# A four-stage transformer block on one core: experts six slots later, the first and last batch's chains stretched, the middle ones packed

### What does this kernel compute?

```python
x = x + LN(attention(LN(x)))        # 16 heads of 8, ALiBi bias, softmax
x = x + LN(base + LoRA experts(LN(x)))   # gating = softmax(router)
x = x + LN(wkv(LN(LN(x)) ))         # token mixing, scan: den = den*td + k; num = num*td + k*v
gate = LN(x) @ W_gate               # 8 experts, the best 2 kept
y = relu(LN(x) @ W1[e] + b1[e]) @ W2[e] + b2[e]
x = x + LN(mean over e of y * mask)
# 8 batches of 512 rows of 128, float32
```

### What does the change do?

The experts of a batch begin at slot 52 of the batch, not 46, so the list ends six slots later. The chain of the first and of the last batch runs over slots 23.9 to 49.4 (before: 23.9 to 43.9), that of the six between over 26.9 to 41.4. The preparation of batch 3 comes four slots earlier, that of batches 4 to 7 three slots later, with their loads of the stacks of queries and keys. Maxima use four PSUM banks until slot 50, not 44. Three waits are added or replaced where chains may now overlap.

```diff
@@ -54,7 +54,7 @@
 
 SLOTS_OF_BATCH = STEPS
 LAG = 6
-MOE_AT = 46
+MOE_AT = 52
 ROW_RING = 3
 
 PREPARE = [
@@ -62,19 +62,28 @@
     (-12.9, "split_rest"), (-12.6, "split_mid"), (-12.5, "split_low"), (-12.2, "store_parts"), (-6.4, "v_mm"),
     (20.0, "load_skip")]
 CHAIN = [
-    (23.9, "heads_all"), (24.9, "attn_mm"), (25.5, "res_a"), (26.0, "stats_b"), (26.6, "norm_b"), (27.4, "lora_t"),
-    (28.4, "route"), (28.9, "outer"), (29.9, "outer_t"), (30.9, "lora_mm"), (31.3, "stats_bo"), (31.9, "res_b"),
-    (32.4, "stats_c"), (33.4, "norm_c"), (33.9, "wkv_t"), (33.95, "delta"), (34.6, "mix_k"), (34.9, "wkv_k"),
-    (35.2, "mix_v"), (35.9, "wkv_v"), (36.3, "mix_r"), (36.6, "wkv_num"), (36.9, "wkv_r"), (37.5, "wkv_gate"),
-    (38.3, "wkv_mul"), (38.9, "wkv_out"), (39.4, "stats_co"), (40.0, "res_c"), (40.5, "stats_d"), (41.2, "norm_d"),
-    (41.9, "moe_t"), (42.9, "gate"), (43.4, "share"), (43.9, "share_t"),
+    (26.9, "heads_all"), (27.4, "attn_mm"), (27.9, "res_a"), (28.4, "stats_b"), (28.9, "norm_b"), (29.4, "lora_t"),
+    (29.9, "route"), (30.4, "outer"), (30.9, "outer_t"), (31.6, "lora_mm"), (31.9, "stats_bo"), (32.4, "res_b"),
+    (32.9, "stats_c"), (33.9, "norm_c"), (34.6, "wkv_t"), (34.65, "delta"), (34.9, "mix_k"), (35.1, "wkv_k"),
+    (35.4, "mix_v"), (35.6, "wkv_v"), (35.9, "mix_r"), (36.1, "wkv_r"), (36.15, "wkv_num"), (36.6, "wkv_gate"),
+    (37.1, "wkv_mul"), (37.4, "wkv_out"), (37.9, "stats_co"), (38.4, "res_c"), (38.9, "stats_d"), (39.4, "norm_d"),
+    (39.9, "moe_t"), (40.4, "gate"), (40.9, "share"), (41.4, "share_t")]
+
+SPREAD_CHAIN = [
+    (23.9, "heads_all"), (24.9, "attn_mm"), (25.79, "res_a"), (26.38, "stats_b"), (27.09, "norm_b"), (27.9, "lora_t"),
+    (29.4, "route"), (29.8, "outer"), (30.9, "outer_t"), (32.4, "lora_mm"), (32.63, "stats_bo"), (33.34, "res_b"),
+    (33.93, "stats_c"), (35.11, "norm_c"), (35.9, "wkv_t"), (35.95, "delta"), (36.53, "mix_k"), (36.9, "wkv_k"),
+    (37.24, "mix_v"), (37.9, "wkv_v"), (38.53, "mix_r"), (38.89, "wkv_num"), (39.4, "wkv_r"), (39.95, "wkv_gate"),
+    (40.89, "wkv_mul"), (41.4, "wkv_out"), (42.19, "stats_co"), (42.9, "res_c"), (43.75, "stats_d"),
+    (44.93, "norm_d"), (45.9, "moe_t"), (47.9, "gate"), (48.65, "share"), (49.4, "share_t")]
+SUMS = [
     (MOE_AT + 16.36, "expert_sum"), (MOE_AT + 17.1, "yt"), (MOE_AT + 17.4, "stats_do"), (MOE_AT + 17.9, "res_d")]
 STACK_DMAS = 2 * len(SLOTS)
 STACKS_AT, STACKS_EVERY, STACKS_EVERY_FIRST = -9.9, 0.4, 0.7
 BUILDS = 2 * PAIRS
 BUILD_BANKS = (2, 3, 6)
 
-WIDE_SLOTS = 44
+WIDE_SLOTS = 50
 BANKS_MAX_WIDE = (0, 1, 4, 5)
 
 
@@ -113,13 +122,18 @@
                 at = -12.55
             if (b, name) == (1, "load_x"):
                 at = -27.5 - base
+            if b == 3 and at < -12.0:
+
+                at -= 4.0
+            if b > 3 and at < -12.0:
+                at += 3.0
             if b > 0 or name != "store_parts":
                 add(base + at, name, b)
-        for at, name in CHAIN:
+        for at, name in (SPREAD_CHAIN if b in (0, BATCH - 1) else CHAIN) + SUMS:
             add(base + at, name, b)
         if b > 0:
             for k in range(STACK_DMAS):
-                add(base + STACKS_AT + (STACKS_EVERY if b > 1 else STACKS_EVERY_FIRST) * k, "stack", b, k)
+                add(base + STACKS_AT + (3.0 if b > 3 else 0.0) + (STACKS_EVERY if b > 1 else STACKS_EVERY_FIRST) * k, "stack", b, k)
         for g in range(GROUPS):
             add(base + HG * g + 4.19, "max_t", b, g)
             add(base + HG * g + LAG + 4.92, "head_out", b, g)
@@ -494,6 +508,8 @@
 
             def store_shares(b):
                 sp.wait_ge(S["misc_free"], use("share_t", b) + 1)
+                if b >= 2:
+                    sp.wait_ge(S["x_share_s"], at(b - 1, 0, EXPERTS))
                 sp.dma_start(shares[b % 2], share_t[:]).then_inc(S["shares_stored"], 16)
 
             def share_row(b, e):
@@ -738,7 +754,8 @@
 
             def shares_copied(b):
                 if b > 0:
-                    act.wait_ge(S["x_share_s"], at(b, 0, EXPERTS))
+                    act.wait_ge(S["y_mm"], at(b - 1, 1, UNITS_E))
+                    act.wait_ge(S["shares_stored"], at(b, 0, 1) * 16)
                 from_misc("share_t", b, share_t[:], src=ps[0:EXPERTS, BANK_MISC, :])
 
             def hidden_block(b, n):
@@ -1128,6 +1145,8 @@
             def attn_bias(b):
                 if b == 0:
                     dve.wait_ge(S["bo_centred_s"], 1)
+                if b > 0:
+                    dve.wait_ge(S["res_c"], at(b, 0, 1))
                 dve.wait_ge(S["misc_ready"], use("attn_mm", b) + 1)
                 dve.tensor_tensor(normed["ao"][:], tiles(misc), bo[:].unsqueeze(1).to_broadcast([P, NT, D]), ALU.add
                                   ).then_inc(S["misc_free"], 1)
```

### Where does the old version spend its time?

The page is one execution under the profiler, slowest core; times in us unless marked ns, Lnnn a source line. Parts: engine busy times, 40 slices in busy tenths (PEclk is TensorE's granted clock), DMA queues, the critical chain, the costliest instruction groups (busy, mean ns, idle before and its releaser), DMA issues.

```text
span 1093.3 us, 13910 instructions
## 1 busy us (share of the span) xinstructions
PE 982.8 (90%) x4174; PEld 362.5 (33%) x4176; DVE 606.2 (55%) x2076; ACT 592.6 (54%) x1148; POOL 481.3 (44%) x871
## 2 busy tenths in 40 slices
PE   6887876678899988999799998999999999989997
PEld 2221122133233332334233332334233333544443
DVE  2587676785576563864576563864677444334100
ACT  4556655555555546565565546565556565534332
POOL 5235545553555355453545345443645363332110
PEclk8999988999999999999999998999999999999998
DMA  2313310211021101211121100201100110110110
GB/s 58 114 43 89 86 34 8 59 37 52 21 65 48 54 21 36 61 30 49 30 62 52 54 21 27 70 30 40 40 20 2 40 40 20 34 44 10 40 48 10
DMA packets 42306, 46.47 MB, mean 43 GB/s; under 512 B 7803, under 2 KB 31598, under 8 KB 40878
## 3 DMA queue, kind: packets, MB, share of 16 engines
q1 hardware_dynamic: 42230, 45.57, 15.0%
HBM read 37.40 MB, written 7.73 MB: 41 GB/s over the span
## 4 chain that ended last, share of the span: by engine, by line
PE 70%; DVE 14%; POOL 5%; ACT 4%; SPq 3%; issue 3%; DMA 0%; POOLq 0%; ACTq 0%; DVEq 0%
PE ps L779 66%; DVE biased L1104 5%; PE ps L790 2%; DVE den L1200 2%; SPq L427 1%; PE ps L904 1%; DVE x_res L1071 1%; ACT normed_a L707 1%; ACT probs L694 1%; DVE normed_do L1071 1%; POOL rstd_c L545 1%; POOL rstd L572 1%; POOL rstd_a L545 1%; DVE stats_c L1061 1%; DVE stats_do L1061 1%
## 5 line engine op out<-in xcount | busy, mean ns | idle before, releaser
L1104 DVE CUSTOM_DVE_ANT_0 biased<-ps,band 128x512 bf16<-128x512 f32 x512 | 329.3, 683 | 248.3 <-PE ps L779 247.5
L602 POOL TENSOR_TENSOR probs<-probs,near 128x128 f32<-128x128 f32 x512 | 248.8, 492 | 352.8 <-ACT probs L694 344.5
L694 ACT ACTIVATE probs<-ps 128x512 f32<-128x512 f32 x512 | 277.8, 597 | 34.9 <-PE ps L779 33.3
L779 PE MATMUL ps<-hidden,w 128*128 128x512 f32 x512 | 281.8, 632 | 0.0
L779 PE MATMUL ps<-x_share,w 128*128 128x512 f32 x512 | 266.9, 603 | 15.7 <-ACT hidden L749 15.4
L749 ACT ACTIVATE hidden<-ps 128x512 f32<-128x512 f32 x256 | 152.7, 596 | 224.0 <-PE ps L779 223.1
L779 PE MATMUL ps<-q_stack,k_stack 62*128 62x512 bf16 x512 | 165.7, 397 | 21.4 <-ACT probs L694 19.7
L779 PE MATMUL ps<-k_stack,q_stack 60*128 60x512 bf16 x512 | 163.1, 395 | 16.4 <-DVE maxima L1104 15.6
L779 PE MATMUL ps<-probs,v_aug 128*9 128x512 f32 x1024 | 141.1, 625 | 2.6 <-POOL probs L602 2.6
L779 PEld LDWEIGHTS ps<-hidden,w 128*128 128x128 f32 x512 | 83.0, 190 | 150.2 <-issue 84.5
L779 PEld LDWEIGHTS ps<-x_share,w 128*128 128x128 f32 x512 | 90.3, 192 | 97.4 <-issue 75.3
(11 more groups left out here) (233 smaller groups left out, 944.0 us busy)
## 6 DMA issues: line engine op xcount, KB each, us to landing
x_row<-shares SPq DMA_DIRECT2D x64, 256.0 KB, 3.5
qk_parts_dram<-qk_parts SPq DMA_DIRECT2D x84, 64.0 KB
q_stack<-qk_parts_dram SPq DMA_DIRECT2D x42, 128.0 KB
k_stack<-qk_parts_dram SPq DMA_DIRECT2D x42, 128.0 KB
w<-in_w SPq DMA_DIRECT2D x16, 256.0 KB, 4.2
x_in<-in_x SPq DMA_DIRECT2D x8, 256.0 KB, 4.5
q_stack<-max_parts SPq DMA_DIRECT2D x128, 2.0 KB
x_skip<-in_x SPq DMA_DIRECT2D x8, 256.0 KB, 3.6
```

The costliest lines, as they stand in the source:

```text
L602: pool.tensor_tensor(block_, block_, near[:, head(g, r), :], ALU.mult).then_inc(S["near_done"], 1)
L694: act.activation(probs[:, step % 2, r, :], ps[:, BANK_EXP[v % 2], :], ACT.Exp, scale=SLOPES[head(step // NT, r)]).then_inc(S["exp_done"], 1)
L779: return pe.matmul(out, lhs, rhs, start=start, stop=stop, skip_group_check=True, **kw)
L1104: dve.tensor_tensor_reduce(biased[:, u % 4, :], ps[:, bank_of_max(UNITS * b + u), :], band[:, (NT - 1 - i) * P:(NT - 1 - i) * P + SEQ], 1. ...
```

### How fast was the old version?

| what | value |
|---|---|
| median of 3 runs | 1098.49 us (1096.31 to 1099.24) |
| profiled execution | 1095.07 us, span 1093.3 us |
| mean granted TensorE clock | 0.963 |
| TensorE (PE) busy | 982.8 us, 90% of the span |
| VectorE / ScalarE / GpSimd busy | 606.2 / 592.6 / 481.3 us |
| TensorE busy in 280-300, 640-660, 960-980 us | 15.61, 15.20, 16.80 us |
| maxima passes (4 a slot) in 160-180 us and in 440-460 us | 18 and 13 |
| window with the first expert products; window with the last maxima pass | 260-280 us; 880-900 us |

### What did the forecast say?

TensorE was taken to bound the kernel wherever experts run beside attention, with only its idle time able to move. The terms -9 - 2 + 5 - 14 - 2 + 6 sum to -16 us, so 1082 us, range 1063 to 1100 us.

### Faster or slower?

Faster: a run takes 1.1% less time than it did.

The kernel after takes 1085.6 us (median of four runs, 1082.74 to 1088.58) against 1098.63 us before (median of four): ratio 0.9886, 95% interval [0.9865, 0.9906], so 13.0 us faster. The profiled execution after took 1085.57 us, its span is 1083.8 us, 9.5 us less than the span before.

What follows compares the result with a forecast made beforehand.

Steps and rivals of the forecast that it cites:

- The middle gives 14 us back: Preparations of batches 4 to 7, three slots later, clear the chain's double norm on GpSimd; 14 us of TensorE idle time return.
- loses 6 us to packed chains: In the packed middle chains, division, scans and maxima share 1.3 slots between products instead of 2; charged 1 us a batch.
- near 20 us idle in four windows: TensorE idle once a batch, in the windows at 409 us (5.8 us) and 280, 520, 640 us (about 4.4 to 4.8 each).
- 9 from the stretched chain: Attention alone, 180 to 220 us: of 16.5 us idle, about 9 us return with 25.5 chain slots instead of 20.
- 5 for the late start: Six more slots without experts lose about 5 us, priced from 3.5 us idle over 4.5 slots in the 160 us window.
- The clock drops less in the first part: Attention alone, windows from 180 to 220 us, clock once at 0.66: a clock that drops less gives 2 us.
- The stretched last chain gives 2 us: At 960 us, where the last chain is stretched, 2 us of the 3.2 us idle return.
- The strongest way to a slower kernel: Most steps of six packed chains find input late, holding TensorE 6 us a batch: about 1112 us; chance of slower 0.11.

### Why the prediction had the right time but the wrong split

**Main cause.** The kernel became 13.0 us faster because two norms no longer stand in opposite orders in the lists of two engines. Before, the double norm of a chain (the norm of a norm) stood ahead of the norm of a later batch's preparation in GpSimd's list, while ScalarE's list had the preparation first. ScalarE stood still for 5.77 us, and TensorE for 4.00 us behind it. After the change both lists have the double norm first, at 403 us, and the preparation's norm 14 us later. From the timeline of the kernel before, the end of the double norm on GpSimd, the preparation's shift behind it (begun only at 407.35 us, ready at 409.06), and the hidden block that TensorE waited for until 411.27 us:

```profile
407.20 0.20 POOL L554 TENSOR_TENSOR shift_c<-shift_c,rstd 128x4 f32<-128x4 f32 x1
407.35 0.20 POOL L550 TENSOR_TENSOR shift_a<-zeros,moments_a 128x4 f32<-128x4 f32 x1
...
408.86 0.20 POOL L554 TENSOR_TENSOR shift_a<-shift_a,rstd_a 128x4 f32<-128x4 f32 x1
...
410.65 0.57 ACT L749 ACTIVATE hidden<-ps 128x512 f32<-128x512 f32 x1
```

A kernel like the one before, in which only the preparation's statistics moved ahead of the chain's, by 0.3 slots, took 1079.6 us against 1098.8 us. The Trainium skill, Perfetto Trace Analysis, section "Tensor Engine Instruction (MATMUL, LD_WEIGHTS)", says that the execution queues of VectorE, ScalarE and GpSimd are "strict FIFO"; this trace agrees: the hidden block at 410.65 us started only behind the norm that waited.

**Step by step.**

- *About 16 us less, 1082 us, in a range of 1063 to 1100 us.* Measured 1085.6 us, 13.0 us less. The total was near by luck: terms that were wrong by more than 10 us offset each other.
- *The middle gives 14 us back and loses 6 us to packed chains, 8 us net.* The mechanism named, the norm queued behind the double norm, is the one that the runs show; both sizes were off. Between slot 52 and the last maxima pass the time fell by 21.8 us, and moving the preparations alone made the whole kernel 26 us faster. The forecast took 14 us of the near 20 us idle in four windows and held that only idle time can move there, but the half clock beside each wait went too: a period of one batch fell by 6.0 us, 4.2 us of it idle time and 1.75 us busy time (115.80 to 114.05). The charge of 6 us for the packing fits the middle by itself: with the preparations moved and experts still at slot 46, the stretch took 554.7 us with packed chains against 548.8 us with the old ones, and a period 118.2 us against 116.5. But the whole kernel lost 14.0 us by the packing there (1086.9 against 1072.9 us), and 11.6 us with the experts at slot 52 and the last chain stretched as well (1092.6 against 1081.0 us), about twice the charge. Where the rest of it lies was not settled.
- *The first part gains 6 us: 9 from the stretched chain, 2 from the clock, less 5 for the late start.* This is the step that failed most, in sign. To slot 52 the kernel after lost 14.6 us, with the 12 expert blocks that moved to the end set aside at 1.79 us each. The stretched chain did help: with the old first chain instead, the kernel took 1092.6 us against 1085.6 us. But the late start was priced as idle time of an ordinary window without experts, 0.8 us a slot, when the loss is that the expert blocks fill time there which TensorE otherwise wastes. With the preparations moved and the old chains, six slots with 12 blocks took 42.1 us and without them 34.6 us: the blocks cost 7.5 us there, and 21.1 us in the last part. The late start with its banks and waits cost 8.1 us of the whole (1081.0 against 1072.9 us). Nor was the idle time of 180 to 220 us the first chain's alone: the same two norms met there too, ScalarE waited 6.92 us, and TensorE 5.68 us behind it. From the timeline of the kernel before:

```profile
185.07 1.65 ACT L707 ACTIVATE normed_a<-x_in,shift_a,rstd_a 128x128 f32<-128x128 f32 x4 [6.92 <-POOL shift_a L554]
...
187.26 0.60 PE L779 MATMUL ps<-q_stack,k_stack 62*128 62x512 bf16 x1 [5.68 <-ACT probs L694]
```

- *The clock drops less in the first part.* It dropped more. Between slots 24 and 46 TensorE's idle time went from 35.6 to 32.0 us, and its granted clock from 0.88 to 0.81; in slots 46 to 52 the clock was 0.80, where it had been 0.97 with experts. The busy time rose by 4.4 us (90.80 to 95.20) where the idle time shrank by 3.6, and the stretch took 127.2 us against 126.4.
- *The stretched last chain gives 2 us.* The part behind the last maxima pass took 2.3 us less, with the moved blocks set aside; with all chains old and the experts at slot 52 it took 231.6 us against 229.7 us, so the term was about right.
- *The strongest way to a slower kernel, 6 us a batch lost to the packed chains.* It didn't come: they cost 1.7 us a period and 11.6 to 14.0 us of the whole. Half a slot was also put too low there, at 3.3 us: in the middle it is 3.9 us (123.4 us / 32).

**Where the gain went.** Moving the preparations alone gave 1072.9 us, 26 us less than before. The full change gives half of that: the late start takes 8.1 us back and the reshaped chains 4.6 us. Of these, the packed middle chains and the stretched last one cost 11.6 us, and the stretched first one gives 7.0 us. The packed chains and the moved preparations also overlap in what they do: with the preparations put back into the full change the kernel took 1087.1 us, the same within its interval, because a chain half a slot later sets the two norms in the good order too. The parts don't simply add: with packed chains the step from experts at slot 46 and old first and last chains to the full change was worth 1.3 us (1086.9 to 1085.6).

### What carries over to other kernels?

Where several engines run one list in order, look for a wait of an engine that isn't the bottleneck and ask what stood ahead of its releaser in that engine's own queue: swapping two entries may be worth as much as rebuilding a schedule. Moving filler work out of a stage with idle time saves less there than it costs in a stage that is full, so price it at both places. Before a change of many parts is kept, run its parts alone; here one of them was worth twice the whole.

### What did the runs show of the hardware?

In the kernel before, TensorE's granted clock fell to half beside its long waits for ScalarE's hidden block. The waits, 3.43 us and three times 4.00 us long, ended at 287.9, 411.3, 534.7 and 658.1 us; the clock was at half for 3.4 us from 288.9, 411.7 and 534.6 us and for 6.8 us from 657.5 us. In the kernel after, in which those waits are gone, it stays at full from 302.4 to 1080.7 us. As an estimate, 3.4 us at half the clock cost up to 1.7 us more, and 6.8 us up to 3.4 us.

A residual addition on VectorE, 128x128, takes from 0.34 us to 1.37 us. From the statistics of instructions on the residual tile, of the kernel after (duration in ns, least/median/most):

```profile
L1088 DVE SCALAR_TENSOR_TENSOR x_res<-normed_ao,rstd_co,x_res x32: 336/540/1368, 240.1 to 983.9; 128x128 f32<-128x128 f32 x32
```

The median before was 346 ns and the longest 546 ns. In four batches of the kernel after the packed chains put this step beside the split of queries and keys on GpSimd; from its timeline:

```profile
557.09 2.33 POOL L597 TENSOR_TENSOR qk<-qk,qk_parts 128x512 f32<-128x512 f32 x2
557.22 3.27 DVE L1088 SCALAR_TENSOR_TENSOR x_res<-normed_ao,rstd_co,x_res 128x128 f32<-128x128 f32 x4
```

Four additions took 3.27 us, where four times the least time is 1.34 us, and the first two of them (1.18 and 1.25 us) ended just behind the two subtractions of GpSimd. The Trainium skill, SBUF — State Buffer, section "Who interferes with whom", says that a VectorE instruction with two SBUF inputs contends with a GpSimd instruction that reads SBUF; the trace agrees. No run shows how much of the packed chains' 1.7 us a period comes from it.
